# Layer 1's cross attention with values in two half-precision pieces under a bound

**Profiler page.** How to read it: one execution, slowest core, us unless ns; L and a number is a source line. 1 busy time by engine, 2 the same in 40 slices (tenths; PEclk the granted TensorE clock), 3 DMA queues, 4 the chain that set the end, 5 groups by cost and what they waited for, 6 DMA issues and landing times. The chain is left out here.

```text
span 3171.6 us, 76646 instructions
## 1 busy us (share of the span) xinstructions
PE 2683.0 (85%) x32393; PEld 2114.9 (67%) x32394; DVE 2200.4 (69%) x3880; ACT 1917.2 (60%) x2968; POOL 1218.9 (38%) x1347
## 2 busy tenths in 40 slices
PE   6999999965899999983676734999999999999995
PEld 5777777744677777762335733788888888888874
DVE  6888788744777778762426755677777777777772
ACT  3777777741577777772105702677777777777762
POOL 2777777730577777770114302111111111111110
PEclk7999999985899999996788755999999999999997
DMA  2000000010000000005586411000000000000002
GB/s 114 25 13 25 25 25 13 13 50 23 24 14 25 25 25 19 19 2 214 204 353 191 134 73 35 2 13 14 14 13 14 13 14 13 13 14 13 2 2 87
DMA packets 33101, 152.72 MB, mean 48 GB/s; under 512 B 3328, under 2 KB 3584, under 8 KB 27392
## 3 DMA queue, kind: packets, MB, share of 16 engines
q1 hardware_dynamic: 30720, 141.63, 12.2%
q0 software_dynamic: 2048, 6.29, 0.5%
HBM read 147.78 MB, written 0.13 MB: 47 GB/s over the span
## 5 line engine op out<-in xcount | busy, mean ns | idle before, releaser
L1136 DVE TENSOR_TENSOR l3x_plo<-l3x_p,l3x_phi 128x512 f16<-128x512 f32 x392 | 290.2, 740 | 120.5 <-ACT l3x_phi L997 115.4
L889 POOL TENSOR_TENSOR l3x_negated<-l3x_shift,l3x_maxima 128x4 f32<-128x4 f32 x56 | 32.9, 587 | 698.9 <-DVE l3x_maxima L1122 698.9
L996 ACT ACTIVATE l3x_p<-psum,l3x_unscale 128x512 f32<-128x512 f32 x392 | 269.3, 687 | 41.3 <-PE psum L1291 38.2
L410 ACT ACTIVATE l0x_p<-psum 128x1024 f32<-128x1024 f32 x196 | 201.3, 1027 | 132.1 <-PE psum L668 99.1
L410 ACT ACTIVATE l1x_p<-psum 128x1024 f32<-128x1024 f32 x196 | 201.3, 1027 | 131.3 <-PE psum L668 98.4
L314 POOL TENSOR_TENSOR l0x_plo<-l0x_p,l0x_phi 128x1024 f16<-128x1024 f32 x98 | 222.1, 2267 | 147.3 <-ACT l0x_phi L411 147.2
L314 POOL TENSOR_TENSOR l1x_plo<-l1x_p,l1x_phi 128x1024 f16<-128x1024 f32 x98 | 221.9, 2264 | 147.1 <-ACT l1x_phi L411 147.0
L997 ACT ACTIVATE l3x_phi<-psum,l3x_unscale 128x512 f16<-128x512 f32 x392 | 267.3, 682 | 0.0
L506 DVE TENSOR_REDUCE l0x_maxima<-psum 128x1 f32<-128x448 f32 x448 | 248.5, 617 | 13.8 <-DVE l0x_vrest L495 7.3
L506 DVE TENSOR_REDUCE l1x_maxima<-psum 128x1 f32<-128x448 f32 x448 | 248.3, 617 | 12.6 <-DVE l1x_vrest L495 0.9
L1118 DVE TENSOR_REDUCE l3x_maxima<-psum 128x1 f32<-128x448 f32 x448 | 256.5, 614 | 0.0
(11 more groups left out here) (828 smaller groups left out, 9696.9 us busy)
## 6 DMA issues: line engine op xcount, KB each, us to landing
experts_up<-w_up SPq DMA_DIRECT2D x32, 1024.0 KB, 18.3
experts_down<-w_down SPq DMA_DIRECT2D x32, 512.0 KB, 22.3
l0x_ctx<-ctxT SPq DMA_DIRECT2D x14, 896.0 KB, 4.6
l1x_ctx<-ctxT SPq DMA_DIRECT2D x14, 896.0 KB, 4.6
l2x_ctx<-ctxT SPq DMA_DIRECT2D x28, 448.0 KB, 4.1
l2x_ctx<-ctx SPq DMA_DIRECT2D x28, 448.0 KB, 3.9
l3x_ctx<-ctxT SPq DMA_DIRECT2D x14, 896.0 KB, 4.5
l3f_w<-mlps SPq DMA_DIRECT2D x3, 2180.0 KB, 8.5
```

Of the source, the lines that this page charges most:

```text
L410: nc.scalar.activation(p32[:, u], src, ACT.Exp)
L996: nc.scalar.activation(shape(p32[:, at % 2]), src, ACT.Exp, scale=unscale[:, g:g + 1])
L1136: nc.vector.tensor_tensor(plo[:, at % 2], p32[:, at % 2], phi[:, at % 2], ALU.subtract).then_inc(plo_ready, 1)
```

**Timings so far.**

- time, median of 3: 3167.58 us
- profiled execution: its own time / span of its trace: 3173.51 us / 3171.6 us
- mean granted TensorE clock (1 is full): 0.913
- TensorE (PE) busy: 2683.0 us, 85%
- VectorE (DVE) busy: 2200.4 us, 69%
- ScalarE (ACT) busy: 1917.2 us, 60%
- GpSimd (POOL) busy: 1218.9 us, 38%
- busy in 900 to 1200 us, inside layer 1's cross attention: PE, DVE, ACT, POOL: 275.75, 233.67, 223.13, 227.34 us

**Reference program.**

```python
def l1_xattn(x_q, x_kv):                  # x_q: 128 x 256 (layer-normed), x_kv: 12544 x 256
    q = split_heads(x_q @ wq.T + bq)      # 16 heads, 16 numbers each
    k = split_heads(x_kv @ wk.T + bk)
    v = split_heads(x_kv @ wv.T + bv)
    p = softmax(q @ k.T / sqrt(16))       # per head 128 x 12544
    return merge_heads(p @ v) @ wo.T + bo
x = x + l1_xattn(layernorm(x), ctx_1024)
```

**Modification.** In layer 1 a value is scaled and kept as two half-precision pieces. ScalarE writes the first as before, and VectorE now writes the second directly into `v`; `vrest`, GpSimd's two operations a tile and TensorE's wait for them are left out. In `sums` each head and tile has two products, phi with both value pieces and plo with both, where it had a third, phi with the third piece. For the scaling a bound on the values is worked out ahead of the first key (largest context entry times the largest column sum of the absolute weights), the value weights are multiplied by a power of two on GpSimd and split there, and the result is scaled back at the end. Layer 0 is as it was.

```diff
-    VW = 3 * dh + 1
+    FIRST = name == "l0x"
     AW = 2 * dh + 1
+    VW = 3 * dh + 1 if FIRST else AW
...
-        v = s.sb("v", [P, 2, TPC, heads, VW], BF16)
+        v = s.sb("v", [P, 2, TPC, heads, VW], BF16 if FIRST else F16)
... gpsimd
+            if not FIRST:
+                pool.wait_ge(inverse_ready, 1)
+                scaled = p32[:, 1, 0:DT * D].rearrange("p (k n) -> p k n", k=DT)
+                for k in range(DT):
+                    last = nc.gpsimd.tensor_tensor(scaled[:, k], wv(0, k), inverse[:].to_broadcast([P, D]), ALU.mult)
+                chain(last)
+                for k in range(DT):
+                    last = nc.gpsimd.tensor_tensor(wvh[:, k], scaled[:, k], zeros, ALU.add)
+                chain(last)
+                nc.gpsimd.tensor_tensor(wvl[:], scaled, wvh[:].bitcast(F32), ALU.subtract).then_inc(weights_split, DT)
...
-                    if more:
+                    if more and FIRST:
                         value_parts(i, st + 1, t)
... scalar
+            if not FIRST:
+                for k in range(DT):
+                    nc.scalar.activation(wabs[:, k], wv(0, k), ACT.Abs).then_inc(wabs_ready, 1)
-            for hi, w in ((wkh, wk), (wvh, wv)):
+            for hi, w in ((wkh, wk), (wvh, wv)) if FIRST else ((wkh, wk),):
... vector, after the first chunk's clo and ahead of qT
+            if not FIRST:
+                dve.wait_ge(bound_in_psum, 1)
+                nc.vector.tensor_reduce(bound[:], ps[:, 5, 0:D], AX.X, ALU.max)
+                dve.wait_ge(root_back, 1)
+                chain(nc.vector.tensor_copy(top_all[:], ps[:, 6, P:P + 1]))
+                chain(nc.vector.tensor_scalar(bound[:], bound[:], top_all[:], 1.02, ALU.mult, ALU.mult))
+                chain(nc.vector.tensor_scalar(bound[:], bound[:], 2.0 ** -40, None, ALU.max))
+                chain(nc.vector.tensor_scalar(power[:].bitcast(I32), bound[:].bitcast(I32), 0x7F800000, None,
+                                              ALU.bitwise_and))
+                chain(nc.vector.reciprocal(inverse[:], power[:]))
+                nc.vector.tensor_scalar(vback[:], power[:], 2.0 ** -14, None, ALU.mult)
+                nc.vector.tensor_scalar(inverse[:], inverse[:], 2.0 ** 14, None, ALU.mult).then_inc(inverse_ready, 1)
... vector, value_rest
+                if not FIRST:
+                    nc.vector.tensor_tensor(v[:, st % 2, t, :, dh + 1:AW],
+                                            ps[:, RING0 + at % RINGS, 0:D].rearrange("p (h w) -> p h w", h=heads),
+                                            v[:, st % 2, t, :, 0:dh], ALU.subtract).then_inc(ring_free, 1)
+                    return
... tensor, sums
-                pe.wait_ge(v_ready, count(i, TPC, at + 1))
+                if FIRST:
+                    pe.wait_ge(v_ready, count(i, TPC, at + 1))
...
-                        parts.append((low, left, v[:, b, t, h, AW:VW]))
+                        if FIRST:
+                            parts.append((low, left, v[:, b, t, h, AW:VW]))
... tensor, after q and ahead of the first key
+            if not FIRST:
+                pe.wait_ge(row_ready, 1)
+                nc.tensor.matmul(ps[:, 6, P:P + 1], ones1[0:1, :], topsT[:], start=True, stop=True).then_inc(root_back, 1)
+                pe.wait_ge(ones_ready, 1)
+                pe.wait_ge(wabs_ready, DT)
+                for k in range(DT):
+                    last = nc.tensor.matmul(ps[:, 5, 0:D], onesb[:], wabs[:, k], start=(k == 0), stop=(k == DT - 1))
+                last.then_inc(bound_in_psum, 1)
+                pe.wait_ge(inverse_ready, 1)
```

More of the change, by code:

```diff
@@ L173, in narrow_attention @@
     LOOPS = (NCH - 2) // BODY
-    VW = 3 * dh + 1
+    FIRST = name == "l0x"
     AW = 2 * dh + 1
+    VW = 3 * dh + 1 if FIRST else AW
     UW = per * P
     ACC, RING0, RINGS = 4, 5, 3
-    FIRST = name == "l0x"
     TOPS = (6, 6, 6, 6, 6, 2, 0)
@@ L225, in narrow_attention @@
         khi, klo = s.sb("khi", [P, 2, DT, CH], F32R), s.sb("klo", [P, 2, DT, CH], F32R)
-        v = s.sb("v", [P, 2, TPC, heads, VW], BF16)
-        vrest = s.sb("vrest", [P, 2, D])
+        v = s.sb("v", [P, 2, TPC, heads, VW], BF16 if FIRST else F16)
+        if FIRST:
+            vrest = s.sb("vrest", [P, 2, D])
+        else:
+            wabs, ones1 = s.sb("wabs", [P, DT, D], BF16), s.sb("ones1", [P, P])
+            topsT, top_all, bound = s.sb("topsT", [1, 1]), s.sb("top_all", [P, 1]), s.sb("bound", [P, 1])
+            power, inverse, vback = s.sb("power", [P, 1]), s.sb("inverse", [P, 1]), s.sb("vback", [P, 1])
         p32 = s.sb("p32", [P, 2, UW])
@@ L253, in narrow_attention @@
          shift_in_psum, fall_ready, keep_ready, acc_scaled, acc_free, st_full, phi_ready, plo_ready, plo_pool,
-         pv_done, o_ready, oT_in_psum, oT_ready, y_in_psum, chain_sem, pool_chain, ctx_in) = s.signals(
+         pv_done, o_ready, oT_in_psum, oT_ready, y_in_psum, wabs_ready, top_in_row, row_ready, root_back, bound_in_psum,
+         inverse_ready, chain_sem, pool_chain, ctx_in) = s.signals(
             "ones_ready weights_upper weights_split q_in_psum q_ready hi_ready lo_ready ctx_seen k_in_psum khi_ready "
@@ L257, in narrow_attention @@
             "shift_in_psum fall_ready keep_ready acc_scaled acc_free st_full phi_ready plo_ready plo_pool "
-            "pv_done o_ready oT_in_psum oT_ready y_in_psum chain_sem pool_chain ctx_in")
+            "pv_done o_ready oT_in_psum oT_ready y_in_psum wabs_ready top_in_row row_ready root_back bound_in_psum "
+            "inverse_ready chain_sem pool_chain ctx_in")
         ctxT = core.dram["ctxT"].rearrange("(k p) n -> p k n", p=P)
@@ L449, in _ @@
             nc.vector.tensor_copy(identb[:], ident).then_inc(ones_ready, 1)
+            if not FIRST:
+                nc.vector.memset(ones1[:], 1.0)
             chain(nc.vector.memset(maxima[:], -3.0e38))
@@ L452, in _ @@
             norm.vector(dve, chain)
-            for n, (hi, lo, w) in enumerate(((wkh, wkl, wk), (wvh, wvl, wv))):
+            if not FIRST:
+                dve.wait_ge(top_in_row, 1)
+                nc.vector.tensor_reduce(topsT[:], ps[0:1, 6, 0:P], AX.X, ALU.max).then_inc(row_ready, 1)
+            for n, (hi, lo, w) in enumerate(((wkh, wkl, wk), (wvh, wvl, wv)) if FIRST else ((wkh, wkl, wk),)):
                 dve.wait_ge(weights_upper, DT * (n + 1))
@@ L583, in _ @@
             chain(nc.vector.reciprocal(rden[:], acc[:, :, dh:dh + 1]))
+            if not FIRST:
+                chain(nc.vector.tensor_scalar(rden[:, :, 0], rden[:, :, 0], vback[:], None, ALU.mult))
             o3 = o[:].rearrange("p (h w) -> p h w", h=heads)
@@ L595, in _ @@
         def _(pe):
+            if not FIRST:
+                nc.tensor.transpose(ps[0:1, 6, 0:P], core.top_ctx[:], ident).then_inc(top_in_row, 1)
             norm.tensor(pe)
```

**Forecast.** The prediction took TensorE to bound the stretch from 900 to 1200 us. From 3167.6 us it took 33 for products and 2 for `plo`, and added 2 for the start: 3134.6, expected 3135 us, 8 times in 10 between 3126 and 3149.

**Effect.** New time over old: 0.9906, so faster.

The changed kernel took 3138.85 us (median of 4 executions, 3136.19 to 3139.87) where the kernel before took 3167.61 us on the same chip: 0.9906 of the time, with a 95% interval of 0.9889 to 0.9923, 28.8 us less. The profiled execution took 3139.87 us, with a span of 3138.1 us.

What follows compares the result with a forecast made beforehand.

Steps and rivals of the forecast that it cites:

- What bounds the kernel: Layer 1's cross attention, 900 to 1200 us: TensorE sets the pace, busy 275.75 of the 300 us.
- the 16 products a tile: In `sums`, 16 of 50 products go, 25 ns each: 39 us over 98 tiles, of which 33 us were counted.
- What GpSimd's two operations are worth: Two operations a tile lie off the path; without them VectorE's `plo` may run a little faster, 2 us gained.
- the serial chain ahead of the first key: Before layer 1's first key: one reduction and seven small VectorE operations, less the weight split leaving VectorE, cost 2 us.
- GpSimd's split of the value weights: At the start of layer 1: it hides behind the first keys, so no time was added for it.
- the maxima on VectorE: In tiles where VectorE has no slack, the maxima then set the pace, so not all of the 39 us arrives.
- The way to a slower kernel: Maxima set the pace everywhere, both `plo` collide once more in 14 steps, 1.5 us each: 3191 us; chance of slower 0.03.

**Why the prediction hit the time and missed the cause.**

The forecast was 3135 us, in a range of 3126 to 3149; measured were 3138.85 us, 28.8 us less than before where 32.6 were expected. That the sum came out is luck: two wrong attributions filled each other up. The main cause of the gain is that GpSimd's in-order queue no longer holds the middle of each step: of the 2.60 us by which a step became shorter, 2.44 lie in that stretch, which went from 20.54 to 18.10 us.

- **What bounds the kernel.** The prediction said that TensorE sets the pace of layer 1's cross attention, as it is busy 92% of the stretch from 900 to 1200 us. That is true of a part of a step only. A step was 44.68 us, and for 20.54 us of it, from tile 2 to the running maximum, GpSimd worked through its queue in order without a gap; it set the pace there, at a busy share of 76% over the 300 us, below TensorE's 92% and VectorE's 78%. Its idle time lay in the other tiles. The Trainium skill, in Perfetto Trace Analysis, section Identifying the Most-Contended Engine, names the engine with the highest occupancy as the one to work on first, and judges TensorE's headroom by other measures than its matmul busy share. The measurement here differs: engines took turns within a step, and GpSimd held a good part of it with less occupancy than VectorE or TensorE.
- **What the removed products are worth.** The prediction put 33 us on the 16 products a tile. Left out alone in the kernel before, they brought 5 us (0.9983 of the time, 0.9973 to 0.9992) and 0.42 us a step, and GpSimd's gapless stretch stayed 20.53 us long. The price of one, 25 ns, was right; TensorE mostly waited where it had worked, 37.0 us in place of 23.2 in 300 us.
- **What GpSimd's two operations are worth.** The prediction said that they lie off the path and added 2 us for VectorE's probabilities. This is the step that failed. With two operations of the same size put back on GpSimd, for which nobody waits, the stretch was 20.41 us again and the changed kernel took 3165.84 us: 27.0 of the 28.8 us are gone, some 5 of them by a lower clock in five steps. At the full clock 1.80 of the 2.60 us a step are gone. Only with GpSimd relieved do most of the saved products arrive. With all products kept and GpSimd relieved the kernel gained 1.01 us a step: the stretch was 2.03 us shorter, but the rest of the step 1.02 us longer, as TensorE, without a wait in the last 17 us of the step, now held its end. Neither part is worth much alone; the pair is. A smaller part is VectorE's own: with its wait for its value write put back alone, a step was 0.40 us longer.
- **The start.** The prediction put 2 us on the serial chain ahead of the first key, and had GpSimd's split of the value weights hide behind the first keys. Leaving chain and split out brought the first shift rows 4.2 us earlier. The chain's operations on VectorE took some 1.6 us, near the price. The term was too small in good part because GpSimd's split does not hide from VectorE: a cast of 0.69 us took 1.64 us beside it, and VectorE's six operations on the queries 8.4 us in place of 6.5.
- **What does not arrive.** The prediction had the maxima on VectorE set the pace in tiles without slack. That seems to be the state of the kernel now: with a further 17 products a tile left out, 42 us of TensorE's work at 25 ns each, the time was 3136.51 us, 2.3 us less and not clear of the changed kernel, and TensorE's waits for VectorE grew from 24.8 to 37.3 us in 300 us. That VectorE's maxima are what holds it was not tried by taking work off VectorE.
- **The way to a slower kernel.** The prediction feared 3191 us, with the maxima in charge everywhere and the two `plo` colliding more often. The kernel got faster, and VectorE's `plo` fell from a mean of 1467 to 1429 ns.

What could have been read beforehand: in the trace before, ScalarE waits for GpSimd's `plo` in the 300 us seven times, once in every step (total us, times, longest us), and GpSimd's timeline has no gap in the tiles 2 to 5.

```profile
ACT l1x_p L410 <- POOL l1x_plo L314: 8.3, 7, 1.2
```

The prediction uses neither. They make GpSimd a candidate and no more, as TensorE's own waits in that stretch are only 1.21 us; it took the run with the products alone left out to tell the two apart.

What stays open: why the tail after the last shift rows is 0.5 us longer than before, 36.1 in place of 35.6 us, is not known; without the bound and the scaling back it was 36.2 us, so these are not the reason. TensorE's wait for GpSimd's value pieces was not put back by itself.

**What to carry to other kernels.**

Before pricing work taken off the busiest engine, look through one period of the loop for each other engine's longest stretch without a gap: an in-order queue that is idle a quarter of the time may still set the pace of half the period. A gapless engine is a candidate only: take its work, or that of the busiest engine, away alone and see whether the stretch keeps its length. If a change takes work off two engines, test each part alone, since savings on engines that take turns are worth much more together (2.60 us a step) than apart (0.42 and 1.01). After the change look again who is gapless; here it is VectorE in the middle tiles, and further products saved on TensorE bring little (0.5 of 2.8 us a step).

**What the runs showed of the hardware.**

VectorE and GpSimd can hold each other off for nearly a whole instruction. In the kernel before, VectorE's `plo`, 1.22 us alone, is recorded with 2.77 us from 1039.63 us on, while GpSimd's subtraction for the context runs from 1039.23 to 1041.33: it ends at 1042.40, 1.07 us after GpSimd's end, as if it had hardly begun before. GpSimd's next `plo`, recorded from 1041.28 us, took 3.13 us in place of 2.13 and ends 2.01 us after VectorE's. The Trainium skill, in SBUF — State Buffer, section Who interferes with whom, states that a VectorE instruction with two inputs in SBUF contends with a GpSimd instruction that reads SBUF. The same section of the Trainium skill calls the port pair that the two share an exclusive lock. The trace agrees, in both directions. So each such collision also makes GpSimd's queue longer: in the kernel before, three instructions of the gapless stretch took 1.0 us more each than the same ones elsewhere (3.08 us in place of 2.10, 1.64 in place of 0.64, and 3.13 in place of 2.13), 3.0 of its 20.54 us.

A lower clock can follow a wait, but need not. In the run with GpSimd loaded again TensorE sat idle for some 1.5 us ahead of a value product in each step. Two such waits, and for each a window of 2 us behind it, with the granted clock behind POOL's busy time:

```profile
994.87 0.19 PE L752 MATMUL psum<-l1x_v,l1x_phi 128*128 128x33 f16 x1 [1.52 <-POOL l1x_plo L332]
1038.75 0.19 PE L752 MATMUL psum<-l1x_v,l1x_phi 128*128 128x33 f16 x1 [1.54 <-POOL l1x_plo L332]
```

```profile
997.50:999.50 2.00, 2.00 (x13) 1.73 (x11) 1.84 (x5) 1.04 (x2) 2.00 (x2) 0.50 0.00 0
1041.50:1043.50 2.00, 1.91 (x12) 1.30 (x12) 2.00 (x4) 1.95 (x3) 2.00 (x2) 1.00 0.00 0
```

At 997.50 to 999.50 us the granted clock is 0.50, which is 1.2 GHz of 2.4; behind the equally long wait of the next step it stays at 1.00. The first of these steps took 44.77 us and has a second stretch of lower clock near its start, before that wait (0.59 and 0.56 from 965.50 to 969.50 us); the next took 43.87 us. So the wait by itself does not explain the lower clock, and what decides it stays open.
